# GpSimd clamps and rounds the sigmoid of a quantised gated FFN, VectorE multiplies and takes the maxima

### Which function is being tuned?

```python
# tokens (32 images x 68 tokens, 256 wide): patches -> norm -> matmul -> norm, joined with text;
# then attention with fake quantisation, then the FFN:
def act_qdq(x):                       # 16 bit, one scale for the whole tensor
    scale = max(max(abs(x)) / 32767, 1e-12)
    return clip(round(x / scale), -32768, 32767) * scale
def fixed_qdq_u16(x):
    return clip(round(x * 65536), 0, 65535) / 65536
x    = act_qdq(x)
up   = act_qdq(x @ lpbq_dequant(w_up).T)      # 2176 tokens x 768
gate = act_qdq(x @ lpbq_dequant(w_gate).T)
sig  = fixed_qdq_u16(sigmoid(gate))
gate = act_qdq(gate * sig)
o    = act_qdq(gate * up)
return o @ lpbq_dequant(w_down).T
```

### What does the change do?

The clamp and rounding of the sigmoid is now issued by GpSimd, at the end of its program. For group n it waits for the sigmoid of group n, and for n above 0 also for VectorE's product of group n - 1. VectorE's product of group n waits for it by the semaphore `sig_y`, as before. The operation, its tiles and all else are the same.

```diff
@@ GpSimd's program, at its end
             pool.wait_ge(sem("x2T"), len(TWOS))
             for part in range(4):
                 ffn_weight(2, part)
+            for n in range(NBG):
+                s = sig[n % SIGS]
+                pool.wait_ge(sem("sigm"), n + 1)
+                if n:
+                    pool.wait_ge(sem("hid"), n)
+                pool.tensor_scalar(s, s, 65535.0 / 65536.0, MAGIC16, ALU.min, ALU.add).then_inc(sem("sig_y"), 1)
@@ VectorE's program
             def hidden(n):
 
                 s, g = sig[n % SIGS], group(gate, n)
-                dve.wait_ge(sem("sigm"), n + 1)
-                V.tensor_scalar(s, s, 65535.0 / 65536.0, MAGIC16, ALU.min, ALU.add).then_inc(sem("sig_y"), 1)
                 dve.wait_ge(sem("sig_y"), n + 1)
                 V.scalar_tensor_tensor(g, s, MAGIC16, ints(n), ALU.subtract, ALU.mult).then_inc(sem("hid"), 1)
```

### Where does the old version spend its time?

How to read it: one execution, slowest core, us unless ns; L and a number is a source line. 1 busy time by engine, 2 the same in 40 slices (tenths; PEclk the granted TensorE clock), 3 DMA queues, 4 the chain that set the end, 5 groups by cost and what they waited for, 6 DMA issues and landing times.

```text
span 432.0 us, 8308 instructions
## 1 busy us (share of the span) xinstructions
PE 324.4 (75%) x3209; PEld 268.8 (62%) x3209; DVE 296.0 (69%) x566; ACT 237.9 (55%) x366; POOL 121.3 (28%) x189
## 2 busy tenths in 40 slices
PE   7889747778879999987722999999998000059997
PEld 7577546356768888877402888877886000048886
DVE  5689987784775566653996533348999999953331
ACT  1466655965656766676266133339985399033330
POOL 7413520872853796842102520000000000000000
PEclk9999968998999999996955899999999555559999
DMA  9990242181345444100000000000000000001111
GB/s 182 371 392 23 74 170 75 37 171 36 75 102 107 93 105 90 35 4 2 0 1 0 2 0 0 0 0 0 0 0 2 0 0 0 1 0 49 61 49 49
DMA packets 21477, 25.43 MB, mean 59 GB/s; under 512 B 9105, under 2 KB 18322, under 8 KB 21410
## 3 DMA queue, kind: packets, MB, share of 16 engines
q1 hardware_dynamic: 17698, 24.32, 20.9%
q10 hardware_dynamic: 3712, 0.60, 1.0%
q0 software_dynamic: 32, 0.03, 0.0%
HBM read 12.59 MB, written 4.46 MB: 39 GB/s over the span
## 4 chain that ended last, share of the span: by engine, by line
DVE 41%; PE 40%; ACT 5%; issue 5%; DMA 4%; SPq 3%; POOL 1%; ACTq 0%; POOLq 0%; DVEq 0%
PE ps L1610 11%; PE ps L1636 11%; PE ps L1478 5%; PE ps L1466 4%; DVE arena L1279 3%; DVE mxs L1280 3%; DVE arena L1238 3%; DVE mxs L1242 3%; DMA arena<-in_x 3%; DVE arena L1103 3%; DVE negm L1097 3%; DVE st L939 3%; DVE mxs L1247 2%; DVE mxs L957 2%; PE ps L1450 2%
## 5 line engine op out<-in xcount | busy, mean ns | idle before, releaser
L1610 PE MATMUL ps<-arena 128*128 (+1 forms) x384 | 89.1, 394 | 0.8 <-ACT arena L794 0.8
L1610 PEld LDWEIGHTS ps<-arena 128*128 128x128 f32 x384 | 72.6, 190 | 16.9 <-ACT arena L794 2.0
L794 ACT ACTIVATE arena<-ps 128x544 f32 (+1 forms) x48 | 29.7, 623 | 38.9 <-PE ps L1610 38.8
L1636 PE MATMUL ps<-arena 128*128 128x256 f32 x204 | 45.9, 389 | 2.8 <-ACT arena L841 2.8
L1097 DVE TENSOR_REDUCE negm<-ps 128x8 f32<-128x544 f32 x32 | 23.0, 718 | 34.3 <-PE ps L1455 34.3
L1318 PE MATMUL ps<-ident,sc 128*128 128x128 f32 x7 | 2.7, 387 | 58.3 <-DVE sc L1282 32.9
L1636 PEld LDWEIGHTS ps<-arena 128*128 128x128 f32 x204 | 39.9, 196 | 8.8 <-ACT arena L841 3.1
L702 ACT ACTIVATE arena<-arena,sc 128x544 f32<-128x544 f32 x32 | 23.9, 748 | 34.6 <-DVE arena L1103 34.6
L1466 PE MATMUL ps<-ident,arena 128*68 128x128 f32 x256 | 34.2, 278 | 7.2 <-ACT arena L709 7.2
L1318 PEld LDWEIGHTS ps<-ident,sc 128*128 128x128 f32 x7 | 1.1, 161 | 59.8 <-DVE sc L1282 33.1
L1478 PEld LDWEIGHTS ps<-arena 128*64 128x64 f32 x1024 | 33.3, 141 | 6.6 <-issue 6.6
(11 more groups left out here) (215 smaller groups left out, 693.6 us busy)
## 6 DMA issues: line engine op xcount, KB each, us to landing
arena<-arena SPq DMA_DIRECT2D x64, 136.0 KB, 2.9
arena<-in_x SPq DMA_DIRECT2D x3, 768.0 KB, 11.6
h<-token_scratch SPq DMA_DIRECT2D x1, 2176.0 KB, 9.5
out<-h SPq DMA_DIRECT2D x17, 128.0 KB, 1.7
arena<-in_txt SPq DMA_DIRECT2D x1, 1024.0 KB, 11.2
token_scratch<-in_txt SPq DMA_DIRECT2D x1, 1024.0 KB, 9.6
arena<-in_L_tok_W_mlp SPq DMA_DIRECT2D x3, 256.0 KB, 6.4
arena<-in_L_attn_Wqkv SPq DMA_DIRECT2D x1, 768.0 KB, 9.8
```

Source lines behind the costliest of these rows:

```text
L794: act.activation(dst[:, 2 * m:2 * m + 2, bass.ds(GT * n, GT)], ps[:, 2 * m:2 * m + 2, 0:GT], ACT.Copy).then_inc(sem(f"{which}_out"), 1)
L1610: ins = mm(ps[:, 2 * m + a, 0:GT], w[:, c, P * (2 * m + a):P * (2 * m + a + 1)], x2T[:, c, bass.ds(GT * n, GT)], start=c == 0, stop=c == D ...
L1636: ins = mm(ps[:, t % 4, 0:D], up[:, c, P * t:P * (t + 1)], downT[:, c, :], start=c == 0, stop=c == MC - 1)
```

### How long did it take before?

| | |
|---|---|
| median of 3 runs | 431.37 us |
| the profiled execution's own time | 433.73 us |
| its span in the trace | 432.0 us |
| PE (TensorE matmul) busy | 324.4 us, 75% |
| DVE (VectorE) busy | 296.0 us, 69% |
| ACT (ScalarE) busy | 237.9 us, 55% |
| POOL (GpSimd) busy | 121.3 us, 28% |
| chain that ended last | DVE 41%, PE 40%, ACT 5%, issue 5%, DMA 4%, rest 5% |

### Faster or slower?

Change in run time: +3.6%.

The changed kernel takes 445.89 us (median of 4 runs, 444.19 to 450.14) against 430.80 us for the kernel before (429.99 to 431.47): 3.6% slower, ratio 1.0361 with a 95% interval of 1.0322 to 1.0401.

A forecast was written before the change was run, and what follows sets the result against it. VectorE was taken to set the pace between 293 and 349 us; six clamps of 1.04 us gained less 0.5 us gave 5.7 us, 431.4 - 5.7 = 425.7 us; predicted 425.8 us, range 424.3 to 428.0.

The forecast's parts named there:

- the price of one clamp: GpSimd's clamp of 1632 columns: estimated at 1.56 us, from 1.47 us for a like operation on 1536 columns.
- the clamps hidden beside two maxima: From group 2 on, each clamp runs beside two VectorE maxima taking 3.6 us, so it costs no time.
- the main sum: Six clamps gained on VectorE, less 0.5 us lost in group 1: 6 x 1.04 - 0.5 = 5.7 us.
- no other wait took over: Last move of `up` lands at 331.75 us, VectorE's last maximum of `up` comes at 332.1; ScalarE's rounding has slack.
- VectorE's maxima and GpSimd don't slow each other: Maxima kept 0.72 us each beside GpSimd at 243 to 251 us, so no mutual slowing was expected.
- The tail: Slower case: contention between VectorE and GpSimd, above 4.7 us a clamp or maxima slowed as much, about 437 us; chance 0.04.

### Why was the prediction wrong?

**The main cause.** The prediction priced the clamp at 1.56 us from "a like operation", a multiply-then-add that GpSimd did on 1536 columns in 1.47 us. The clamp is a minimum-then-add, and on GpSimd that takes 5.69 us for 1632 columns, 3.65 times as long. That term, the price of one clamp, failed and decided the outcome. It is the computation and nothing around it: with the minimum alone replaced by a multiply (so that the value was scaled and not clamped), in the same place, on the same tiles and with the same waits, the operation took 1.55 us and the kernel 426.63 us, 1.2% faster than before (ratio 0.9821 to 0.9948) and close to the 425.8 us that had been forecast for the change, where the change took 445.89 us, 3.6% slower. Added on spare columns while GpSimd was otherwise idle, the minimum-then-add took 5.59 us for 1600 columns, the multiply-then-add 1.53 us. VectorE, on 1632 columns, took 1.01 us for the clamp and 1.07 us for a multiply-then-add, so its rows gave no warning.

**It isn't the minimum as such.** On the same 1600 columns add-then-add took 5.61 us, multiply-then-minimum 5.60, subtract-then-minimum 5.59, and a minimum, a multiply or an add alone 4.24 to 4.25; multiply-add, add-multiply and multiply-multiply took 1.52 to 1.53. From 800 to 1600 columns minimum-then-add cost 3.4 ns a column, multiply-then-add 0.84. Why three pairs are fast and nothing else that was tried is stays open: a special routine for them would fit, and no run looks inside GpSimd. The Trainium skill, GPSIMD Engine Reference, section "Engine selection", puts GpSimd with one input at roughly the line rate. The fast pairs, at 0.84 ns a column, may be what is meant; the slow pairs take four times as long, 3.4 ns a column, and there the measurement decides.

**Where the time went.** The prediction had the clamps hidden beside two maxima that take 3.6 us from group 2 on. 5.69 us don't hide there. Since each clamp also waits for the preceding product, a group became clamp 5.69 + product 1.86 + hand-overs 0.26 = 7.81 us in place of 6.46, and VectorE, whose work had shrunk as forecast, idled 2.43 us in each of groups 2 to 6. Against the kernel before, groups 0 and 1 lost 7.81 us together and groups 2 to 6 1.35 each; the last group's clamp was ready in time and gave back the 1.04 us that it had cost VectorE: 13.5 us in all. The medians differ by 15.1 us, and the rest isn't the change's as far as the traces show. 1.0 us of it is VectorE's wait for the first matmuls behind the last scale, 4.96 against 3.95 us; the granted clock there was 0.50 of full speed throughout, the lower level of 1.2 GHz, against a mean of 0.60. But kernels with the clamp still on VectorE and a few spare operations on GpSimd showed 4.96 us as well, and the clamp with its two operations exchanged, just as slow as the change's, showed 3.84. The other 0.6 us is within the spread of the runs.

**What held.** The rest of the main sum came out. With the operation at 1.55 us (the kernel with the multiply) the first product started 0.66 us late (forecast 0.6), the second 0.54 (0.5), and the last 5.72 us early (5.7); no other wait took over, and the groups came 5.4 us apart. That VectorE's maxima and GpSimd don't slow each other held as well: 1.84 to 1.85 us each beside a clamp. The Trainium skill says the same of these reductions (SBUF — State Buffer, section "Who interferes with whom"), and the traces agree.

**The tail was too thin and too cheap.** The prediction named the right danger, a clamp above 4.7 us, but as contention, gave it 0.04, and put it at 437 us. The cause was another: the first clamp took 5.70 us with VectorE idle. Both numbers of the tail were off as well. The prediction gave no working for 437 us, 6 us above the kernel before; the first two groups alone, where nothing hides a clamp, lost 7.8 us, and the five that followed 6.75. And 4.7 us was no threshold. Measured at 5.69 us a clamp, groups 0 and 1 lose 4.82 and 2.99 us, groups 2 to 6 lose 1.35 each, and all seven lose a microsecond less for each that the clamp is shorter; with 1.04 us given back at the end, the kernel breaks even at a clamp of some 3.8 us (an estimate from these numbers).

**The wait for the product costs by itself** once the clamp is slow. With that wait taken out the kernel took 438.72 us, between the 431 of the kernel before and the 446 of the change: from the third product on the groups came 5.77 us apart, but the two engines now held each other up (one product took 5.83 us in place of 1.86, one clamp 7.37 in place of 5.69).

### What carries over to other kernels?

Price an operation on GpSimd by a row with the same two arithmetic operations, not only the same instruction and shape: here one word in the instruction, minimum or multiply, is worth a factor of 3.7 in its time and 19 us in the kernel. Before an operation goes to an engine off the path, compare its time with the work that has to hide it in every group, the first and second included; a helper that waits for the product it feeds turns into a link of the chain as soon as it is longer than that work. One such instruction on spare columns, in a stretch where the engine is idle, settles its price: with ten of them added the kernel took 430.21 us in one run, inside the spread of the kernel before.

### What did the runs show of the hardware that was not expected?

- One `TENSOR_SCALAR` on GpSimd with a single operation can be slower than one with two: a multiply alone 4.25 us, multiply-then-multiply 1.52 us, both on 128x1600 float32.
- In the kernel without the wait for the product, VectorE's product, with two inputs in SBUF, and GpSimd's clamp excluded each other for a part of their time. Begun 0.05 us behind the product, the clamp took 7.37 us, 1.68 more than the 5.69 of an undisturbed one. A product begun 0.03 us behind a clamp took 5.83 us, and those begun 3.64 us into one took 2.21. Both fit a product that is held until 4.0 us after the clamp's start and then runs its usual 1.86 (305.41 + 5.83 - 1.86 = 309.38, against 305.38; 314.80 + 2.21 - 1.86 = 315.15, against 311.16); this is inferred from the times. The Trainium skill, SBUF — State Buffer, section "Who interferes with whom", names this pair as contending, and section "SBUF: two separate sides" gives the shared ports to whichever starts first for its whole instruction. The traces agree that the two contend and that the second one waits; but behind a clamp of 5.69 us the hold ended, by the working above, 1.7 us ahead of the clamp's own end, and there the measurement decides.
